# Product-key FFN: the normaliser folded into row factors and threshold, the heads summed by accumulating transposes

**Trace summary.** The page is one execution under the profiler, slowest core; times in us unless marked ns, Lnnn a source line. Parts: engine busy times, 40 slices in busy tenths (PEclk is TensorE's granted clock), DMA queues, the critical chain, the costliest instruction groups (busy, mean ns, idle before and its releaser), DMA issues. The chain is left out here.

```text
span 1095.1 us, 18173 instructions
## 1 busy us (share of the span) xinstructions
PE 962.9 (88%) x5400; PEld 793.5 (72%) x5400; DVE 872.4 (80%) x1833; ACT 726.7 (66%) x2448; POOL 119.4 (11%) x140
## 2 busy tenths in 40 slices
PE   7799977578989898898987699963999999999997
PEld 5567765468979888897986377763777777777776
DVE  5378863569999999999996388867788888888887
ACT  4678837889898988989871688832444444444444
POOL 0000000100000200110120000000222222212220
PEclk9989988789999999999999899975999999999999
DMA  7000000000000000000000000000000000000001
GB/s 240 1 1 0 0 21 1 0 1 1 1 1 1 0 0 0 0 0 0 1 1 1 0 1 0 1 22 0 15 22 22 22 22 14 22 22 22 22 14 39
DMA packets 10650, 15.13 MB, mean 14 GB/s; under 512 B 2033, under 2 KB 8817, under 8 KB 10225
## 3 DMA queue, kind: packets, MB, share of 16 engines
q1 hardware_dynamic: 10320, 13.95, 4.3%
q10 hardware_dynamic: 288, 0.68, 0.2%
HBM read 13.58 MB, written 1.05 MB: 13 GB/s over the span
## 5 line engine op out<-in xcount | busy, mean ns | idle before, releaser
L838 ACT ACTIVATE f0t_prod<-f0t_ex 128x128 f32<-128x128 f32 x896 | 264.3, 387 | 0.9 <-DVE f0t_kept L973 0.7
L751 PE MATMUL f0t_weight<-f0t_diag,f0t_kept 128*128 128x128 f32 x1408 | 178.3, 290 | 40.9 <-DVE f0t_carrier L989 39.2
L751 PEld LDWEIGHTS f0t_weight<-f0t_diag,f0t_kept 128*128 128x128 f32 x1408 | 174.6, 205 | 44.3 <-issue 23.5
L1335 ACT ACTIVATE f1e_gate<-f1e_g 128x512 f32<-128x512 f32 x132 | 79.0, 599 | 171.7 <-PE f1e_g L1256 171.7
L1380 DVE TENSOR_TENSOR f1e_gu<-f1e_gate,f1e_u 128x512 f32<-128x512 f32 x132 | 90.7, 687 | 49.9 <-PE f1e_u L1256 28.9
L955 DVE SCALAR_TENSOR_TENSOR f0t_kept<-f0t_prod,f0t_bar 128x1024 f32<-128x1024 f32 x88 | 116.8, 1327 | 0.6
L1391 DVE TENSOR_TENSOR f1e_hid_lo<-f1e_hid,f1e_hid_hi 128x512 fp32r<-128x512 f32 x132 | 97.9, 741 | 0.1
L1387 DVE TENSOR_TENSOR f1e_hid<-f1e_gu,f1e_c 128x512 f32<-128x512 f32 x128 | 87.9, 687 | 8.4
L251 ACT ACTIVATE a1t_exps<-a1t_scores,a1t_neg_top 128x77 f32<-128x77 f32 x256 | 78.9, 368 | 19.9 <-DVE a1t_neg_top L277 19.6
L251 ACT ACTIVATE a0t_exps<-a0t_scores,a0t_neg_top 128x77 f32<-128x77 f32 x256 | 78.8, 365 | 19.1 <-DVE a0t_neg_top L277 19.1
L1342 ACT ACTIVATE f1e_hid_hi<-f1e_hid 128x512 fp32r<-128x512 f32 x132 | 82.4, 624 | 1.1 <-DVE f1e_hid L1387 1.1
(11 more groups left out here) (223 smaller groups left out, 2094.4 us busy)
## 6 DMA issues: line engine op xcount, KB each, us to landing
f1e_raw<-in_pairs SPq DMA_DIRECT2D x32, 192.0 KB, 2.4
main_x<-in_x SPq DMA_DIRECT2D x1, 1024.0 KB, 10.2
early_downT<-in_downT SPq DMA_DIRECT2D x1, 1024.0 KB, 8.2
early_up<-in_up SPq DMA_DIRECT2D x1, 1024.0 KB, 10.4
out_x<-main_x SPq DMA_DIRECT2D x4, 256.0 KB, 2.9
a0s_wk<-in_Wk SPq DMA_DIRECT2D x1, 512.0 KB, 4.5
a0s_wv<-in_Wv ACTq DMA_DIRECT2D x1, 512.0 KB, 5.6
a0s_wqT<-in_WqT SPq DMA_DIRECT2D x2, 256.0 KB, 7.1
```

The costliest lines, as they stand in the source:

```text
L751: last = nc.tensor.matmul(weight_bank[half][c // 4][:, P * (c % 4):P * (c % 4) + P], kept[:, half, s, P * c:P * c + P], diag[:, k % 2, s, ...
L838: last = nc.scalar.activation(prod[:, half, h, SUBKEYS * a:SUBKEYS * a + SUBKEYS], ex[:, k % 2, Y + SUBKEYS * h:Y + SUBKEYS * h + SUBKEYS] ...
L1335: nc.scalar.activation(gate[:, n % 2, :], g_bank[:, :], ACT.Silu).then_inc(silu_ready, 1)
```

**Starting point.**

| what | us |
|---|---|
| median of 3 runs | 1096.8 |
| span of the profiled execution | 1095.1 |
| TensorE busy (PE) | 962.9 (88%) |
| VectorE busy (DVE) | 872.4 (80%) |
| ScalarE busy (ACT) | 726.7 (66%) |
| GpSimd busy (POOL) | 119.4 (11%) |
| in 450 to 500 us: PE, DVE, ACT | 46.4, 47.4, 45.2 of 50 |
| in 500 to 550 us: PE, DVE, ACT | 46.3, 47.2, 45.0 of 50 |

**Reference program.**

```python
q = hidden_states @ Wq.T                       # reshaped to 2 sides, 4 heads, 64
sim = jnp.einsum('pbthn,hkpn->pbthk', q, keys)
sx, ix = jax.lax.top_k(sim[0], TOPK)           # TOPK = 8
sy, iy = jax.lax.top_k(sim[1], TOPK)
all_scores = (sx[..., :, None] + sy[..., None, :]).reshape(b, t, HEADS, TOPK * TOPK)
all_indices = (ix[..., :, None] * NUM_KEYS + iy[..., None, :]).reshape(b, t, HEADS, TOPK * TOPK)
scores, pk = jax.lax.top_k(all_scores, TOPK)
indices = jnp.take_along_axis(all_indices, pk, axis=-1)
down = down_embed[indices]
up = up_embed[indices]
w = jnp.einsum('btd,bthkd->bthk', hidden_states, down)
w = jax.nn.silu(w) * jax.nn.softmax(scores, axis=-1)
experts_states = jnp.einsum('bthk,bthkd->btd', w, up)
mlp = jax.nn.silu(hidden_states @ Wg.T) * (hidden_states @ Wu.T) @ Wd.T
return mlp + experts_states
```

**Change tried.** The reciprocal of each head's sum is multiplied into 16 row factors for each head (`rows`) and into the threshold (`bar`), on VectorE at the end of `select`. ScalarE's products take their scale from `rows` in place of `ex`, and wait for `rows_ready`. The heads then need no ratio and no diagonal: each of the eight kept units is one stream, and TensorE adds the four heads of a half by transposes that accumulate in PSUM. The clipping sum takes one reduction and one operation. The steps of each engine, outside the functions shown, are in the same order as before. The diff, cut:

```diff
-        pairs = m.sb("pairs", [P, SIM_HEADS, TOPK * TOPK])
         picked = m.sb("picked", [P, SIM_HEADS, TOPK])
         bar = m.sb("bar", [P, SIM_HEADS])
         total, inverse = m.sb("total", [P, SIM_HEADS]), m.sb("inverse", [P, SIM_HEADS])
-        unclipped, unclipped_w = m.sb("unclipped", [P, 2, SIM_HEADS]), m.sb("unclipped_w", [P, 2, SIM_HEADS])
-        ratio = m.sb("ratio", [P, 2])
-        minus_sum, clip_add, carrier = (m.sb(n, [P, 1]) for n in ("minus_sum", "clip_add", "carrier"))
-        diag = m.sb("diag", [P, 2, STREAMS, P])
+        unclipped = m.sb("unclipped", [P, 2, SIM_HEADS])
+        rows = m.sb("rows", [P, 2, SIM_HEADS, ROWS])
+        inside, carrier = (m.sb(n, [P, 1]) for n in ("inside", "carrier"))
         prod = m.sb("prod", [P, 2, SIM_HEADS, HALF])
-        kept = m.sb("kept", [P, 2, STREAMS, HALF])
+        kept = m.sb("kept", [P, 2 * SIM_HEADS - 1, HALF])
...
-        KEEP_LINKS = 4 + (1 in OWN)
-
-        def joined(k, half):
-
-            return k % 2 == 1 and half == 0
+        KEEP_LINKS = 2
+
+        def stream(half, h):
+
+            return prod[:, half, h, :] if half in OWN and h == SIM_HEADS - 1 else kept[:, SIM_HEADS * half + h, :]
 
...
-                    if half == 0:
-                        pe.wait_ge(diag_ready, n + 1)
-                streams = STREAMS - joined(k, half)
                 for c in range(4 * bank, 4 * bank + 4):
-                    for s in range(streams):
-                        last = nc.tensor.matmul(weight_bank[half][c // 4][:, P * (c % 4):P * (c % 4) + P], kept[:, half, s, P * c:P * c + P],
-                                                diag[:, k % 2, s, :], start=(s == 0), stop=(s == streams - 1))
+                    for h in range(SIM_HEADS):
+                        last = nc.tensor.matmul(weight_bank[half][c // 4][:, P * (c % 4):P * (c % 4) + P], stream(half, h)[:, P * c:P * c + P],
+                                                ident[:, :], is_transpose=True, start=(h == 0), stop=(h == SIM_HEADS - 1))
...
             def products(q, k):
                 n = q * T + k
-                act.wait_ge(ex_ready, n + 1)
+                act.wait_ge(rows_ready, n + 1)
                 for half in range(2):
                     for h in range(MADE[half]):
 
-                        act.wait_ge(prod_used, n * UNITS + (MADE[0] * half + (1, 3, 2, 4)[h]))
+                        act.wait_ge(prod_used, n * UNITS + (MADE[0] * half + h + 1))
                         for a in range(HALF_ROWS):
-                            row = X + ROWS * h + HALF_ROWS * half + a
+                            row = HALF_ROWS * half + a
                             last = nc.scalar.activation(prod[:, half, h, SUBKEYS * a:SUBKEYS * a + SUBKEYS],
                                                         ex[:, k % 2, Y + SUBKEYS * h:Y + SUBKEYS * h + SUBKEYS], ACT.Copy,
-                                                        scale=ex[:, k % 2, row:row + 1])
+                                                        scale=rows[:, k % 2, h, row:row + 1])
                         last.then_inc(prod_ready, 1)
...
-        @block.gpsimd
-        def _(pool):
-            def diagonals(q, k):
-                n = q * T + k
-
-                pool.wait_ge(selected, n + 1)
-                if k >= 2:
-                    pool.wait_ge(weight_ready, (n - 1) * 2)
-                r = inverse[:, 0:SIM_HEADS]
-                streams = [P, 1, P]
-                nc.gpsimd.tensor_tensor(diag[:, k % 2, 0:1, :], ident[:, :].unsqueeze(1), r[:, 0:1].unsqueeze(2).broadcast_to(streams), ALU.mult)
-                nc.gpsimd.tensor_tensor(diag[:, k % 2, 1:STREAMS, :], ident[:, :].unsqueeze(1).broadcast_to([P, 2, P]),
-                                        r[:, 2:4].unsqueeze(2).broadcast_to([P, 2, P]), ALU.mult).then_inc(diag_ready, 1)
-
...
                 dve.wait_ge(ex_ready, n + 1)
                 top8 = ex[:, k % 2, TOPS:WIDTH].rearrange("p (s h k) -> p s h k", s=2, k=TOPK)
                 shape = [P, SIM_HEADS, TOPK, TOPK]
-                chain.link(tt(pairs[:, :, :].rearrange("p h (i j) -> p h i j", i=TOPK), top8[:, 0, :, :].unsqueeze(3).broadcast_to(shape),
+                pairs = shifted[:, k % 2, 0:SIM_HEADS * TOPK * TOPK].rearrange("p (h i) -> p h i", h=SIM_HEADS)
+                chain.link(tt(pairs.rearrange("p h (i j) -> p h i j", i=TOPK), top8[:, 0, :, :].unsqueeze(3).broadcast_to(shape),
                               top8[:, 1, :, :].unsqueeze(2).broadcast_to(shape), ALU.mult))
                 before_max()
                 for h in range(SIM_HEADS):
@@ -927,80 +900,53 @@
                 chain.link(last)
 
 
-                nc.vector.tensor_scalar(bar[:, :], picked[:, :, TOPK - 1], 1.0 - 2.0 ** -22, None, ALU.mult)
-
                 chain.link(nc.vector.tensor_reduce(total[:, :], picked[:, :, :], AX, ALU.add))
-
+                chain.link(nc.vector.reciprocal(inverse[:, :], total[:, :]))
+                if k >= 2:
+                    dve.wait_ge(prod_ready, (n - 1) * UNITS)
+                nc.vector.scalar_tensor_tensor(bar[:, :], picked[:, :, TOPK - 1], 1.0 - 2.0 ** -21, inverse[:, :], op0=ALU.mult, op1=ALU.mult)
+                tt(rows[:, k % 2, :, :], ex[:, k % 2, X:TOPS].rearrange("p (h a) -> p h a", a=ROWS),
+                   inverse[:, :].unsqueeze(2).broadcast_to([P, SIM_HEADS, ROWS]), ALU.mult).then_inc(rows_ready, 1)
+                assert chain.n == SELECT_LINKS
+
+            def keep_picked(q, k, half):
+
+
+                n = q * T + k
+                linked = n * KEEP_LINKS
+                if half == 0:
+                    dve.wait_ge(rows_ready, n + 1)
                 if not (isinstance(n, int) and n == 0):
-                    dve.wait_ge(diag_ready, n)
-                chain.link(nc.vector.reciprocal(inverse[:, :], total[:, :]))
-
-                tt(ratio[:, :], inverse[:, 1:4:2], total[:, 0:3:2], ALU.mult).then_inc(selected, 1)
-                assert chain.n == SELECT_LINKS
-
-            def keep_picked(q, k, half):
-
-
-                n = q * T + k
-                linked = n * KEEP_LINKS + half + (q * (T // 2) + (k + 0) // 2) + (half if joined(k, 0) else 0)
-                used = n * UNITS + MADE[0] * half + UNITS
-                if not (isinstance(n, int) and n == 0):
 
                     dve.wait_ge(weight_ready, n * 2 + (half - 1))
 
-                def threshold(dst, h):
+                if half in OWN:
+                    h, shape = SIM_HEADS - 1, [P, HALF_ROWS, SUBKEYS]
+                    tt(prod[:, half, h, :].rearrange("p (a k) -> p a k", k=SUBKEYS),
+                       rows[:, k % 2, h, HALF_ROWS * half:HALF_ROWS * half + HALF_ROWS].unsqueeze(2).broadcast_to(shape),
+                       ex[:, k % 2, Y + SUBKEYS * h:Y + SUBKEYS * h + SUBKEYS].unsqueeze(1).broadcast_to(shape), ALU.mult).then_inc(own_ready, 1)
+                for h in range(SIM_HEADS):
                     if h < MADE[half]:
                         dve.wait_ge(prod_ready, n * UNITS + (MADE[0] * half + h + 1))
+                    else:
+                        dve.wait_ge(own_ready, n * len(OWN) + (OWN.index(half) + 1))
                     src = prod[:, half, h, :]
-                    return nc.vector.scalar_tensor_tensor(dst, src, bar[:, h:h + 1], src, op0=ALU.is_ge, op1=ALU.mult,
+                    last = nc.vector.scalar_tensor_tensor(stream(half, h), src, bar[:, h:h + 1], src, op0=ALU.is_ge, op1=ALU.mult,
                                                           accum_out=unclipped[:, half, h:h + 1])
-
-                own = half in OWN
-                if own:
-                    h, shape = SIM_HEADS - 1, [P, HALF_ROWS, SUBKEYS]
-                    rows = X + ROWS * h + HALF_ROWS * half
-                    tt(prod[:, half, h, :].rearrange("p (a k) -> p a k", k=SUBKEYS), ex[:, k % 2, rows:rows + HALF_ROWS].unsqueeze(2).broadcast_to(shape),
-                       ex[:, k % 2, Y + SUBKEYS * h:Y + SUBKEYS * h + SUBKEYS].unsqueeze(1).broadcast_to(shape), ALU.mult).then_inc(own_ready, 1)
-                both = kept[:, half, 0, :]
-                threshold(both, 0).then_inc(prod_used, 1)
-                threshold(prod[:, half, 1, :], 1).then_inc(keep_chain, 1)
-                threshold(kept[:, half, 1, :], 2).then_inc(prod_used, 1)
-                if joined(k, half):
-                    threshold(prod[:, half, 3, :], 3).then_inc(keep_chain, 1)
-
-                dve.wait_ge(keep_chain, linked + 1)
-                dve.wait_ge(prod_used, used + 1)
-                nc.vector.scalar_tensor_tensor(both, prod[:, half, 1, :], ratio[:, 0:1], both, op0=ALU.mult, op1=ALU.add).then_inc(prod_used, 1)
-                if own:
-
-                    dve.wait_ge(own_ready, n * len(OWN) + (OWN.index(half) + 1))
-                if joined(k, half):
-
-                    dve.wait_ge(keep_chain, linked + 2)
-                    dve.wait_ge(prod_used, used + 2)
-                    second = kept[:, half, 1, :]
```

(33 more changed lines are left out.)

**Forecast.** ScalarE and VectorE, both nearly full, were taken to lose their one-tile overlap. 8 x 26 + 7 x 46 = 530 us against 360 us, with a longer tail about 180 us more: 1278 us, range 1235 to 1325 us.

**Effect.** The kernel now needs 13.0% more time.

The kernel after takes 1238.7 us (median of 4 runs, 1238.5 to 1239.4) against 1096.9 us before: ratio 1.130, 95% interval 1.128 to 1.131. It is slower by 142 us. The prediction was 1278 us with a range of 1235 to 1325 us: the direction and the range held, the size was 39 us too large, and the measured time lies only 4 us above the lower end of the range.

What follows compares the result with a forecast made beforehand.

Steps and rivals of the forecast that it cites:

- the step that the prediction named: ScalarE's products of a tile may not start before VectorE's selection for it, so the one-tile lead is gone.
- an even tile: Step between scaled rows: products 16.7 us, then VectorE's work behind the last product 9.5 us, together 26 us.
- an odd tile: Products 16.7 us, to the join's end some 13 us, TensorE's late work some 10 us, VectorE 6.5 us: 46 us.
- TensorE's transposes: TensorE about level per tile: 64 transposes at 0.178 us, 11.4 us, against 88 weight matmul instructions, 11.1 us.
- The stretch of output, weights and similarities behind the join: Odd tile: TensorE, blocked in the feeds, still owes this work after the join, some 10 us.
- From the top-8 to the next rows: Odd tile's end: VectorE's top-8, mix and selection, 6.5 us.
- From the last product to the join's end: Odd tile: exponentials, silus and last feeds until VectorE's hidden-layer join ends, some 13 us.
- a longer tail: Added to 530 us against 360 us from first to last tile, making about 180 us more in all.
- A loss of TensorE's clock: TensorE waiting longer could lose clock; no size given, it widens the range upward.
- The rival of the prediction: ScalarE still finds rows ready, overlap stays, saved joins give some 20 us: 1077 us; faster by over 0.3%: 3%.

**Why the prediction was right, and which terms were off.**

**The main cause.** The change made ScalarE's products of a tile wait for VectorE's selection of that tile, because their scale now holds the normaliser. Before, ScalarE worked a whole tile ahead. This is the step that the prediction named, and it held. This wait alone, put into the unchanged kernel by one line, took it from 1095.5 to 1264.2 us; taken out of the changed kernel (the products scaled by the plain exponentials) it left 1067.8 us in place of 1238.7 us. The wait costs 169 us in the one and 171 us in the other, the removed work gives back 26 to 28 us, and 142 us remain.

**Right: how the loss is built.** The prediction summed an even tile (products, then VectorE's work behind the last product: 26 us) and an odd tile (products, silus, join, TensorE's late work, top-8, selection: 46 us). Measured were 25.2 and 43.3 us on average. The odd tile is longer because VectorE's join of the hidden layer stands between its two halves and needs feeds (TensorE's inputs of the experts) that need silus, which ScalarE issues only after all products: TensorE waits 124.9 us for silus over seven tiles, where it waited 6.4 us. This is read from the waits; no run moved the silus. With the lead given back to even tiles alone the kernel took 1193.4 us and the odd steps stayed long, 44.0 us, so the even part is separate from the odd one: of the 164 us by which the stage is longer than with the lead everywhere, 52 us are in the even steps and 112 us in the odd ones.

**Off: TensorE's transposes.** The prediction priced a transpose at 0.178 us, from a group in the attention stage that comes in bursts of two to four (four took 0.66 us, 0.165 us each, also at the full clock), and so held TensorE's work level at 11.4 us a tile. In this stage at the full granted clock 32 of them took 3.66 us, 0.114 us each: 7.3 us a tile there. The stretch of output, weights and similarities behind the join, put at some 10 us, took 7.2 us (467.1 to 474.3 us). Every odd tile waits for one such half of 32 transposes, priced 5.7 us and measured 3.66 us: 2.0 of the 2.7 us by which an odd tile was too long in the sum, 19 us in seven tiles. The even tiles' 0.75 us are another 6 us.

The two other terms of the odd tile were off by less. From the top-8 to the next rows 6.5 us were put down and 5.9 us measured (474.3 to 480.1 us). From the last product to the join's end the prediction wrote some 13 us, though the times it gave for that, 473.8 and 488.2 us, are 14.4 us apart. In the odd tile shown the stretch took 14.7 us (452.4 to 467.1 us), and in the others 0.8 to 1.6 us less by the distance from first silu to first join, so the 13 us came out about right for them, which was luck.

**Off: the ends.** About 10 us were added for a longer tail. From the last selection to the end there are 527.6 us after (1236.7 - 709.1) against 526.5 us before, and the first selection came 4.6 us earlier. That makes 13 us. With the 25 us above it is 38 of the 39 us by which 1278 us was too high. The 4.6 us are not explained: in the other runs of this document the first selection lay between 204.2 and 206.6 us, also in the one that computes as before and only waits otherwise.

**Right, but small: the clock.** A loss of TensorE's clock was named as a risk that the time could come out longer. The granted clock over the stage did go from 0.94 to 0.81, as TensorE waited up to 18 us for silus. With 20 matmuls that nobody reads in that wait the clock of an odd tile stayed at 1.00 and the kernel took 1229.6 us: the clock costs 9 us. With 16 of them 4.2 us of idle time remained, the feeds still began at the lower clock, and nothing was gained (1240.3 us).

**What the removed work is worth.** The rival of the prediction, in which the lead survives and the saved joins give some 20 us, was given 1077 us. With the lead kept and the instructions otherwise those of the change, the kernel takes 1067.8 us, 28 us less than before. The 20 us counted VectorE's joins alone. TensorE's work was held to be level; it isn't, and ScalarE's waits for feeds before a silu shrank from 27.9 to 17.1 us in the stage. VectorE gains besides by GpSimd's diagonals being gone: a threshold of 128x1024 took 1.34 us on average before and 1.28 us in the changed kernel, and 1.28 us too in the kernel before with the one wait, in which the diagonals are written while VectorE waits. Over the 128 thresholds the second difference is 7.6 us of VectorE. How the 28 us divide among the joins, TensorE and GpSimd no run shows.

**What to carry to other kernels.**

Folding a factor into an earlier operand is not free arithmetic: it makes the producer wait for the reduction that yields the factor. Before doing so, read in the timeline which engine is ahead of which and by how much; if the producer works a tile ahead, the price is that lead, and behind it everything that the producer's order puts after the late work (here the silus, and with them the join; both together cost 16 us in every odd tile, against 6.5 us in an even one). Either the factor stays on the side that has it anyway, or the selection that makes it must be moved forward by as much as the lead; the second was not tried here.

**What the runs showed of the hardware.**

An fp32 weight matmul of 128x128 against a diagonal is two instructions in the trace (48 for 8 chunks and 3 streams), 5.52 us for 48 at full clock (449.3 to 454.8 us), 0.115 us each; a transpose of the same tile is one instruction at 0.114 us, also where four of them add up in PSUM. A stream of one chunk thus costs 0.23 us as a matmul and 0.11 us as a transpose, and four transposed heads (0.46 us) cost less than three multiplied streams (0.69 us).

TensorE's clock rises within a burst of transposes. The transposes of the changed kernel alone, after 9.2 us without work (first two stretches) and behind other work (third):

```profile
491.40:494.00 2.60, 2.60 (x13) 2.60 (x14) 0.50 0.00 0
494.00:496.90 2.90, 2.90 (x21) 2.85 (x19) 0.74 0.00 0
468.80:472.30 3.50, 3.46 (x32) 3.46 (x32) 1.00 0.00 0
```

The clock is at its lower level of 1.2 GHz (0.50) first, rises while nothing but transposes runs (0.74 in the second stretch), and is at 2.4 GHz (1.00) throughout in the third. The Trainium skill, page "TensorE: Matmul & The Clock Gate", section "Part 4: PE-mode transpose", puts a 128x128 transpose at about 275 ns in a kernel; here, in fp32, the trace has 273 ns as the mean of those that read `prod` and 299 ns of those that read the kept tile, stretches at the lower clock included, and they overlap to 114 ns each. The same section says that the full clock does not engage for transposes; this trace differs, and the measurement decides.

More clock was not more speed by itself. With 16 filler matmuls the mean clock of the four executions was 0.915 to 0.926 instead of 0.888 and the time the same (1240.3 us against 1238.7 us): the feeds behind the wait, which set the next step, still began at 0.62 and 0.53. With 20 they began at 1.00, the mean clock was 0.930 to 0.934, and 9 us were gained.

GpSimd and VectorE slow each other here. Beside VectorE's thresholds GpSimd took 0.89 and 1.59 us on average for a tile's two diagonal writes, and in the kernel that only waits otherwise, where VectorE is idle, 0.40 and 0.61 us; the thresholds took 1.33 and 1.37 us (those that write `kept` and `prod`) against 1.28 us in both.
